# The keys' copy behind the routing in GpSimd's list of a decoder layer

**Profile.** One profiled execution on the slowest core, in us unless ns is written; L12 is line 12 of the kernel. 1 busy time (PEld: TensorE's weight loads), 2 busy tenths in 40 slices (PEclk: granted clock), 3 DMA queues, 4 the chain that ended last, 5 costly groups with the idle time before them and its releaser, 6 DMA issues.

```text
span 749.5 us, 21180 instructions
## 1 busy us (share of the span) xinstructions
PE 682.1 (91%) x5954; PEld 570.7 (76%) x5954; DVE 632.7 (84%) x2391; ACT 587.8 (78%) x2578; POOL 290.3 (39%) x440
## 2 busy tenths in 40 slices
PE   0566889999999999999999999999999999999887
PEld 0445777888888788888878787887878787777665
DVE  5566888998889989999898999999898999787753
ACT  2564989798988889797979889797979888793732
POOL 7203131444444433433444543333434544232345
PEclk9758999999999999999999999999999999999898
DMA  6704343233343333332333433332323433302100
GB/s 171 222 3 116 102 140 94 74 96 94 100 115 98 99 112 99 80 95 71 90 99 98 113 98 99 99 95 73 90 79 99 112 98 99 90 26 63 38 1 28
DMA packets 79338, 68.69 MB, mean 92 GB/s; under 512 B 12984, under 2 KB 79296, under 8 KB 79296
## 3 DMA queue, kind: packets, MB, share of 16 engines
q1 hardware_dynamic: 79296, 68.20, 32.6%
HBM read 13.38 MB, written 4.19 MB: 23 GB/s over the span
## 4 chain that ended last, share of the span: by engine, by line
PE 68%; DVE 14%; issue 7%; ACT 4%; SPq 3%; DMA 2%; POOL 1%; DVEq 0%; POOLq 0%; ACTq 0%
PE bank L1983 19%; PE bank L1843 11%; PE bank L1855 8%; PE bank L1928 6%; PE bank L1833 5%; PE bank L1884 4%; PE bank L1916 4%; PE small L1902 4%; PE bank L1944 4%; DVE bank L1157 3%; PE bank L1962 2%; SPq L390 2%; ACT space L700 2%; DVE nmax L1157 2%; DVE h L1094 1%
## 5 line engine op out<-in xcount | busy, mean ns | idle before, releaser
L700 ACT ACTIVATE space<-bank,nmax 128x128 f32<-128x128 f32 x1024 | 368.0, 431 | 40.4 <-DVE nmax L1157 21.0
L700 ACT ACTIVATION_READ_ACCUMULATOR space<-bank,nmax 128x1 f32 x1024 | 266.2, 271 | 0.0
L1983 PE MATMUL bank<-w_experts,turned_h 128*128 128x512 f32 x768 | 213.2, 409 | 0.1
L1983 PEld LDWEIGHTS bank<-w_experts,turned_h 128*128 128x128 f32 x768 | 135.5, 191 | 23.6 <-issue 0.8
L1157 DVE CUSTOM_DVE_ANT_0 bank<-bank,mask 128x128 f32<-128x128 f32 x512 | 132.5, 321 | 7.7 <-PE bank L1916 5.7
L558 POOL TENSOR_TENSOR space<-space 128x256 f32<-128x256 f32 x128 | 95.8, 749 | 17.8 <-ACT space L778 2.0
L1100 DVE TENSOR_REDUCE nmax<-bank 128x4 f32<-128x512 f32 x128 | 86.1, 677 | 1.5 <-PE bank L1884 0.3
L510 POOL TENSOR_SCALAR rstd<-moments 128x2 f32<-128x2 f32 x48 | 10.8, 225 | 187.3 <-DVE moments L1087 187.3
L1928 PE MATMUL bank<-ident,space 128*128 128x128 f32 x512 | 78.4, 282 | 3.4 <-ACT space L700 3.1
L1181 DVE SCALAR_TENSOR_TENSOR space<-bank,r_c,space 128x256 f32<-128x256 f32 x128 | 61.7, 482 | 20.9 <-POOL space L612 12.9
L778 ACT ACTIVATE space<-bank,r_c 128x256 f32<-128x256 f32 x128 | 56.1, 507 | 28.5 <-PE bank L1983 17.9
(11 more groups left out here) (115 smaller groups left out, 1292.0 us busy)
## 6 DMA issues: line engine op xcount, KB each, us to landing
qs<-q_split SPq DMA_DIRECT2D x192, 128.0 KB, 2.5
ks_in<-k_split SPq DMA_DIRECT2D x96, 128.0 KB, 2.5
ks<-k_split SPq DMA_DIRECT2D x96, 128.0 KB, 2.4
x_in<-in_x SPq DMA_DIRECT2D x16, 256.0 KB, 2.6
c_in<-in_ctx SPq DMA_DIRECT2D x16, 256.0 KB, 2.8
out<-space SPq DMA_DIRECT2D x16, 256.0 KB, 2.3
space<-in_L_ffn_expert_weights SPq DMA_DIRECT2D x3, 512.0 KB, 7.1
w_tok<-w_row SPq DMA_DIRECT2D x64, 4.0 KB
```

The costliest lines, as they stand in the source:

```text
L700: last = nc.scalar.activation(e[:, u % SLOTS, hh, b, :], scores[:, col:col + P], ACT.Exp, bias=nmax[:, u, hh * PAIR + b:hh * PAIR + b + 1] ...
L1983: last = nc.tensor.matmul(bank[:, bank_of(f"f{f}"), :], turned_h3[:, xp, c, b * TOK:(b + 1) * TOK], WE[:, wp, c, col:col + 2 * D], start=( ...
```

**Timings so far.**

| | before |
|---|---|
| median of three | 750.02 us |
| the profiled execution | 751.27 us, span 749.5 us |
| TensorE (PE) busy | 682.1 us, 91% |
| VectorE (DVE) busy | 632.7 us, 84% |
| ScalarE (ACT) busy | 587.8 us, 78% |
| GpSimd (POOL) busy | 290.3 us, 39% |
| chain that ended last | PE 68%, DVE 14%, issue 7%, ACT 4% |
| granted TensorE clock, mean | 0.966 of full speed |

**Reference program.**

```python
def reference(x, ctx, ...):
    # self-attention, 16 heads of 16: softmax over axis 2, then only the weight
    # sum of each query/key column is used: einsum('neab,neax->neax', A, V)
    x = x + self_attention(layernorm(x))
    # cross-attention, 16 heads, keys within 64 tokens of the query
    x = x + cross_attention(layernorm(x), ctx)
    # experts
    h = layernorm(x)
    probs = softmax(h @ router_w.T)                  # 8 experts
    topk_vals, topk_idx = top_k(probs, 2)
    topk_w = topk_vals / (topk_vals.sum(-1) + 1e-6)
    out = ((expert_out[topk_idx] + probs[topk_idx]) * topk_w).sum()
    return x + out
```

**Change tried.** In GpSimd's list of an iteration, `lay_k1` is moved from ahead of the three routing steps to behind them. It holds for the loop and the iterations written out that use the same list; iterations 16 and 17 have lists of their own, without `lay_k1`. All instructions, their operands and their waits stay as they were.

```diff
                 sum_second()
                 weigh_v()
                 residual2()
-                lay_k1()
                 route_weights()
                 route_spread()
                 route_sum()
+                lay_k1()
                 clear_v2()
                 base()
                 residual1()
```

**Effect.** The kernel now needs 1.3% less time.

The changed kernel takes 741.52 us (four runs, 740.42 to 743.16) beside 751.14 us before on the same chip: a ratio of 0.9867, interval 0.9822 to 0.9913, so 1.3% faster. The profiled execution takes 740.56 us, span 738.7 us, 10.8 us shorter than before.

A forecast was written before the change was run, and what follows sets the result against it. The prediction took VectorE, held up by GpSimd's copy of the keys, to be on the path that sets the loop iteration's length. From 750 us it took 17 and added 3 for the later base: 736 us, range 731 to 743.

The forecast's parts named there:

- The two exclude each other: In the loop, VectorE's r_hot step and GpSimd's keys copy cannot run together: r_hot takes 1.83 us against 0.17.
- 1.6 us for each of ten iterations: Ten iterations where the keys' copy collides with r_hot each get 1.6 us shorter, 16 us in all.
- about 1 us: The first routed iteration, with a shorter collision of copy and r_hot, gains about 1 us.
- Up to 0.3 us in each of twelve iterations comes back, 3 us: The output's base, now behind GpSimd's copy, comes some 0.3 us later and delays VectorE's first sum: 3 us lost.
- The strongest way to the other side, 765 us: Later copy holds another VectorE operation; base 1.5 us later in ten iterations, sum waiting: 765 us; any slowdown given 0.05.

**Why the prediction was right in its direction, and two thirds of its gain came.**

The forecast was 736 us from 750, in a range of 731 to 743; 741.52 us was measured, 9.6 us below the 751.14 of before.

- **The main cause of the measured outcome.** GpSimd's copy of the keys (1.90 us) began 0.09 us ahead of a 0.17 us step of VectorE's routing, r_hot, and held it until the copy ended: 1.83 us. A copy out of PSUM that stands behind it in VectorE's list came late by that, and TensorE waited for it, 0.76 us in the loop iteration looked at and not at all in the one after the change. The new order starts the copy only after that step. Shown: with the copy left where it was and only one operand of r_hot moved to PSUM (and the r_norm step behind it made a reduction, its 1e-6 left out), so that neither is held, the kernel took 741.42 us beside 751.74 before; with the new order it took 741.52 beside 751.14. The iterations took 40.66 and 40.73 us, against 41.71 before. Nothing of the gain is left for the order itself, within the intervals of the two ratios (0.9813 to 0.9893 and 0.9822 to 0.9913).
- **"The two exclude each other" held.** The Trainium skill (SBUF — State Buffer, "SBUF: two separate sides") has VectorE and GpSimd share a port pair that one of them holds for a whole instruction; for VectorE it names operations with two SBUF inputs and those in a two-port performance mode. For the first kind the trace agrees: r_hot with two SBUF tiles was held, 1.83 us. Written as two operations with one tile each it was held as well, 1.82 us, which fits the second kind if they ran in such a mode; no run shows the mode itself. I had read only the first kind, and so expected the one-tile form to pass. With an operand in PSUM the same operation took 0.17 us beside the copy, and the statistics, with one SBUF tile and six results, took 0.74 us with the copy and without it.
- **"1.6 us for each of ten iterations" failed as a size.** It was the largest term of the sum, 16 us. Each iteration was worth 0.98 us (41.71 to 40.73 between the router's products, which come once in each). Nine of them gave 8.9 us, where I had 14.4. VectorE did get 1.63 us back, but TensorE became the limit after the first 1.0: 40.67 of 40.71 us busy, no gap to close. The "about 1 us" for a shorter hold (1.06 us) in the first routed iteration did not come either: the hold went, but that iteration, 43.91 us before, took 44.56 after. TensorE waited 1.36 us for transfers of q in it where it had waited 0.73, some 14 us ahead of the place of the hold.
- **Where the 1.6 came from.** I took the length of an iteration from one start of the copy to the next, 40.12 us. The copy is released by transfers, and there it moved within the iteration: it came 13.94 us behind the router's product in one iteration (199.03 to 212.97) and 13.39 in the next (239.70 to 253.09). The router's products are 40.67 us apart in that same iteration. The 0.55 us was a shift of the mark I had chosen, and I counted it as gain.
- **"Up to 0.3 us in each of twelve iterations comes back, 3 us" failed too, the other way.** The base, the start of the output onto which VectorE adds the experts, did come later, and the first sum waited longer for it, 1.77 us instead of 0.49. But with the copy where it was, r_hot unheld and the base not delayed, an iteration took 40.66 us against 40.73 with the base late: at most 0.07 us each. With the base put ahead of the copy in the new order the kernel took 740.90 us against 741.52, a difference inside the spread. VectorE had the slack.
- **That the sum came as near as it did is partly luck.** The two errors pulled opposite ways: 17 us of gain stood in the sum where 9.6 came, and 3 us given back where next to none is seen; without the second error the forecast would have been 733 us. About 10 iterations times 1 us, with nothing given back, would have said 740 to 741.
- **The strongest way to the other side, 765 us, did not come.** It had the moved copy hold another VectorE operation, with the base late and the sum waiting for it. In the loop iteration looked at, the moved copy held nothing: the two operations that lie wholly beside it are a copy out of PSUM and statistics, and neither is longer (0.69 and 0.74 us, before 0.68 and 0.74). The base did cause waits, but a loss was seen only with VectorE late as well: with VectorE made late by a 1.74 us operation in the changed kernel the time is 760.25 us, above the kernel before, and VectorE waits 1.89 us for the base. The base alone is not shown to be the cause, since with the base ahead of the copy the same kernel took 758.66 us.
- **What isn't settled.** 2.7 us of the profiled gain lie behind the router's product of the last loop iteration. 0.9 us of it are one more iteration that lost its hold (1.60 us, from 628.73; 43.17 us before, 42.24 after). The two iterations behind it differ by 0.1 us together. 1.7 us are the last stretch of the kernel, from its last router's product on (20.77 and 19.11 us), in which TensorE's mean granted clock was 0.84 of full speed in the profile before and 0.91 in the one after; one profile of each can't say whether that belongs to the change. Why the transfers of q came later ahead of the loop was not traced.

**What to carry to other kernels.**

When a tiny VectorE operation has an instance that is ten times its usual length and ends with a GpSimd operation, suspect that one holds the other: reorder, or give the VectorE operation a PSUM operand. One SBUF tile less was not enough here.

Price the removal by the time until the next engine is full, not by the stall: look at the busy time of TensorE in one iteration, and at its waits, before summing. An iteration of the kernel before that escaped the hold would have given the forecast: 40.67 us, with TensorE busy for 40.65. And measure the period of a loop at an operation of the engine that bounds it, never at one that is released by transfers.

**What the runs showed of the hardware that I had not expected.**

- A tensor_scalar of 128x8 from SBUF to SBUF with a single tile was held by GpSimd's copy as long as the two-tile form: 1.82 us for a pair, with a column in SBUF as scalar, and, with a constant as scalar, 0.87 us for a probe that met the copy's last part, against 0.17 us with GpSimd idle. The Trainium skill (VectorE: DVE Perf Modes, "What auto-detection actually checks") says that a single source and a destination in SBUF can run in a two-port mode, by its condition on the dimensions. That the held operations ran in such a mode no run here shows by a duration of its own.
- The copy of the keys is, by the same sign, not the only GpSimd operation that holds. The first r_hot step of an iteration took 0.44 us before (from 333.34) and 0.45 after (from 332.25), against 0.17 in the first routed iteration, and ended both times within 0.03 us of the end of GpSimd's addition x_o (L515: 332.46 + 1.29 and 331.38 + 1.29).
- Held time is reported as busy time. Before, VectorE was busy 38.22 us of a 41.65 us iteration and 36.59 after, with the same 149 instructions; the stall showed in none of VectorE's own waits, only in the longest duration of a group of its operations, and, one step on, in TensorE's wait for VectorE's copy out of PSUM.
